# Three loads of expert weights and two splits at other places in the instruction order of a decoder layer

**Trace summary.** How to read it: one execution, slowest core, us unless ns; L and a number is a source line. 1 busy time by engine, 2 the same in 40 slices (tenths; PEclk the granted TensorE clock), 3 DMA queues, 4 the chain that set the end, 5 groups by cost and what they waited for, 6 DMA issues and landing times.

```text
span 329.4 us, 9723 instructions; the slowest of 8 cores (324.4 to 329.4 us)
## 1 busy us (share of the span) xinstructions
PE 303.3 (92%) x3252; PEld 248.7 (75%) x3252; DVE 261.2 (79%) x623; ACT 189.2 (57%) x457; POOL 246.0 (75%) x496
## 2 busy tenths in 40 slices
PE   7987488888999999989999999999999999999993
PEld 2665356766888888967988889788888887888772
DVE  5895476896888798868898878898787879966873
ACT  2441455675886675864766577664736766554320
POOL 8449638798999899985689886996668976774321
PEclk9999779999999999999999999999999999999999
DMA  6699945755658446155465253555202233200001
GB/s 170 194 224 197 218 122 141 216 138 158 170 161 221 131 123 159 45 156 153 130 188 150 73 149 97 142 138 158 67 1 54 76 90 85 64 4 34 1 16 48
DMA packets 48728, 40.02 MB, mean 122 GB/s; under 512 B 6832, under 2 KB 46120, under 8 KB 48680
## 3 DMA queue, kind: packets, MB, share of 16 engines
q1 hardware_dynamic: 47592, 39.16, 44.8%
q10 hardware_dynamic: 1088, 0.26, 0.4%
HBM read 11.65 MB, written 2.10 MB: 42 GB/s over the span
## 4 chain that ended last, share of the span: by engine, by line
PE 71%; DMA 8%; issue 5%; DVE 5%; SPq 3%; ACT 3%; POOL 2%; ACTq 0%; POOLq 0%; DVEq 0%
PE bank_l L760 12%; PE bank_o L695 9%; PE bank_t L681 8%; PE bank_s L657 8%; PE bank_l L779 6%; PE bank_l L621 5%; DMA stack_q<-negmax_T 4%; PE bank_l L723 4%; PE bank_s L723 4%; PE bank_o L704 4%; PE bank_l L634 2%; PE bank_x L711 2%; DMA stack_q<-part_q 2%; DVE negmax L983 2%; PE bank_x L769 2%
## 5 line engine op out<-in xcount | busy, mean ns | idle before, releaser
L983 DVE TENSOR_REDUCE negmax<-bank_s 128x4 f32<-128x512 f32 x128 | 85.0, 683 | 23.3 <-PE bank_s L657 22.6
L900 ACT ACTIVATE probs<-bank_t 128x512 f32<-128x512 f32 x128 | 73.9, 599 | 27.5 <-PE bank_t L681 16.7
L1210 POOL TENSOR_SCALAR_AFFINE_SELECT probs<-probs 128x512 f32<-128x512 f32 x64 | 42.3, 677 | 11.5 <-ACT probs L900 11.2
L695 PE MATMUL bank_o<-probs,val 128*32 128x128 f32 x1024 | 38.5, 281 | 0.4 <-POOL probs L1210 0.4
L1215 POOL TENSOR_SCALAR_AFFINE_SELECT probs<-probs 128x256 f32<-128x256 f32 x64 | 28.9, 452 | 13.0 <-ACT probs L900 12.8
L1234 POOL TENSOR_TENSOR rstd<-vareps,mhalf 128x1 f32<-128x1 f32 x48 | 28.3, 589 | 4.0
L779 PE MATMUL bank_l<-wo_sb,hid 128*128 128x256 f32 x128 | 30.6, 382 | 0.7 <-ACT hid L948 0.7
L695 PEld LDWEIGHTS bank_o<-probs,val 128*32 128x32 f32 x1024 | 25.5, 110 | 7.6 <-issue 3.4
L657 PE MATMUL bank_s<-stack_k,stack_q 124*128 124x128 bf16 x256 | 23.7, 223 | 6.5 <-DVE negmax L983 2.2
L621 PE MATMUL bank_l<-xT_hl,wqkv_hl 128*128 128x256 f32 x192 | 28.1, 292 | 1.2 <-POOL xT_hl L1260 1.2
L1231 POOL TENSOR_SCALAR vareps<-meanvar 128x1 f32<-128x1 f32 x48 | 11.6, 242 | 22.9 <-DVE meanvar L1023 22.8
(11 more groups left out here) (104 smaller groups left out, 735.7 us busy)
## 6 DMA issues: line engine op xcount, KB each, us to landing
stack_q<-part_q SPq DMA_DIRECT2D x48, 128.0 KB, 2.5
stack_k<-part_k SPq DMA_DIRECT2D x48, 128.0 KB, 2.6
stack_ctx<-part_ctx SPq DMA_DIRECT2D x48, 128.0 KB, 2.4
stack_x<-part_x SPq DMA_DIRECT2D x96, 64.0 KB, 2.0
xT_sb<-in_xT SPq DMA_DIRECT2D x8, 256.0 KB, 4.0
ctxT_sb<-in_ctxT SPq DMA_DIRECT2D x8, 256.0 KB, 4.3
ctxtok_sb<-in_ctx_tok SPq DMA_DIRECT2D x8, 256.0 KB, 3.5
xtok_sb<-in_x SPq DMA_DIRECT2D x8, 256.0 KB, 3.9
```

Of the source, the lines that this page charges most:

```text
L695: mm = pe.matmul(bank_o[VW * a:VW * a + VW, u * P:(u + 1) * P], val[:, k % 4, HPU * u + a, :], probs[:, u, a, :], start=True, stop=True, t ...
L900: act.activation(probs[:, u].rearrange("p a n -> p (a n)"), bank_t[u % 2][:], ACT.Exp, scale=SCALE).then_inc(exped[i], 1)
L983: dve.tensor_reduce(negmax[i][:, HPU * u:HPU * (u + 1)], bank_s[u % 2][:].rearrange("p (a n) -> p a n", a=HPU), AX_X, ALU.max, negate=True ...
L1210: pool.affine_select(out=pr, in_=pr, compare_op=ALU.is_ge, fill=0.0, base=0, pattern=[[0, HPU], [-1, P]], channel_multiplier=1).then_inc(m ...
```

**Starting point.**

| | before |
|---|---|
| median of 3 runs | 334.35 us |
| the profiled execution's own time | 331.28 us |
| its span, slowest core | 329.4 us |
| spans of the 8 cores | 324.4 to 329.4 us |
| granted clock of the 8 cores | 0.978 to 0.995 |
| TensorE matmul busy | 303.3 us (92%) |
| VectorE busy | 261.2 us (79%) |
| GpSimd busy | 246.0 us (75%) |
| ScalarE busy | 189.2 us (57%) |
| DMA | 40.02 MB, mean 122 GB/s |

**Computes.**

```python
x = layernorm(x + attn(x, w_qkv, b_qkv, w_out, b_out))          # softmax over j >= i
x = layernorm(x + xattn(x, ctx, ctx, W_proj, b_proj))           # softmax over |i - j| <= 64
# experts: top 2 of 8 by x @ gate_w, weights by softmax
u = einsum('bnd,edr->bner', x, Wu);  v = einsum('bnd,edr->bner', x, Wv)
Y = einsum('bner,erd->bned', silu(u) * v, Wo)
x = layernorm(x + sum over the two chosen experts of w * Y)
```

**Change tried.** Only turns change. The load (n, half) is of w_u for n = 0 and of w_v for n = 1. Three of the six halves are issued at other turns. The first half of w_u (turn 20) and both halves of w_o (448, 467) stay.

```diff
-    ("load_expert_weights", 1, 0): (67,),
-    ("load_expert_weights", 0, 1): (72,),
+    ("load_expert_weights", 1, 0): (264.5,),
+    ("load_expert_weights", 0, 1): (234.5,),
     ("load_constants", 1): (90,),
-    ("load_expert_weights", 1, 1): (128,),
+    ("load_expert_weights", 1, 1): (269.5,),
...
-    ("split_expert_weights", 0): (116,),
+    ("split_expert_weights", 0): (347.5,),
     ("add_value_bias",): (168,),
-    ("split_expert_weights", 1): (171,),
+    ("split_expert_weights", 1): (378.5,),
```

**Predicted.** The prediction took DMA engines as the limit in the start-up and TensorE from about 80 us. Its terms, -3.2 + 0.9 + 0.5 + 0.8 = -1.0 us, gave 333.35 us, stated as 333.4 us, range 331.3 to 335.4.

**After the run.** Slower: a run takes 1.1% more time than it did.

| | before | after |
|---|---|---|
| median | 334.35 us (5 runs) | 337.42 us (5 runs) |
| ratio after/before, 95% interval | | 1.0111 [1.0071, 1.0150] |
| the profiled execution's own time | 331.28 us | 336.49 us |
| its span, slowest core | 329.4 us | 334.6 us (core 4) |
| spans of the 8 cores, their mean | 324.4 to 329.4, 327.5 us | 328.6 to 334.6, 332.9 us |

The account below looks back on a forecast made before the run.

Parts of the forecast that it names:

- TensorE is the limit from about 80 us on: From about 80 us TensorE was taken as the limit, so what counts is how early the kernel gets there.
- Three loads less in the start-up: Start-up, DMA-bound: without three 256 KB loads the second small transfer of the maxima lands earlier, 3.0 us gained.
- The splits leave the start-up: Start-up, VectorE: removing the splits at 27 and 41.5 us was claimed to gain 0.2 us.
- w_u's half: Just ahead of the last parts of stack_k and stack_q: issue and transfer together cost 0.9 us.
- w_v's halves: Around the second load of x tokens at 62.65 us: 1.0 us of issues, 0.5 us reaching the chain.
- The late splits: Between maxima at about 74 to 84 us: 3.8 us of splits, some 0.8 us reaching TensorE after gaps.
- The case against: Second stage of stacks as DMA-bound as the first: +2.1 us, 336.4 us; slower was given 0.30.

**Why the prediction of 1.0 us faster was wrong.**

The kernel became 3.7 us slower (ratio 1.0111, 1.0071 to 1.0150), outside the range of 331.3 to 335.4 us. Main cause: the two splits of expert weights, put between the row maxima of the second attention stage. With the splits alone at their new turns and all loads as before, the kernel was 3.4 us slower (ratio 1.0103, 1.0066 to 1.0140). The late loads alone cost 1.4 us (1.0042, 1.0000 to 1.0084; the expert weights were not split in that kernel). The two add to more than the measured 3.7 us, within their intervals.

Two marks divide the kernel below: the first scores of x1 (the first matmul of the second attention, at 67.9 us before, mean of the cores) and the first expert matmul (at 101 us). Stage times are from one execution of each kernel.

- **TensorE is the limit from about 80 us on, so only the arrival there counts.** Right from the first expert matmul on: from there to the end the cores take 226.2 us before and 226.5 us after. Too early at 80 us: the wait of TensorE behind the second split ended at 79 to 85 us in the changed kernel.
- **Three loads less in the start-up, 3.0 us gained.** Right mechanism, too large. The second small transfer of the maxima landed at 38.6 us in place of 40.7; the first transposed scores came 1.5 us earlier on average, and 1.9 us with the loads alone moved. I had counted the small transfer as standing behind all bulk bytes. The Trainium skill ("DMA: Bandwidth & Descriptors", section "Queues, rings and completion order") says that a DMA engine takes turns between its queue rows packet by packet, by which a small transfer on ScalarE's row need not wait for all of SyncE's backlog. The trace fits that (on the slowest core of each kernel both waits shrank, by 0.5 and 1.8 us, for up to 3.75 us of bulk taken away) but doesn't isolate it.
- **The splits leave the start-up, 0.2 us gained.** Probably undersized, and in the change's favour: with the splits alone moved, the first scores of x1 came at 65.3 us in place of 67.9. But this is one execution, the fastest of its ten, and about 1 us of the 2.7 goes with a higher granted clock up to that mark (0.967 in place of 0.953). In the changed kernel no such gain is left, for the next point.
- **w_u's half 0.9 us, w_v's halves 0.5 us.** Both were undersized in the changed kernel. TensorE waited 0.9 to 1.8 us on each core for the last part of the queries, which stands right behind w_u's half; before, three cores waited 0.9 to 1.1 us and the others under 0.8. With w_v's halves moved behind the first stacks of x1, so that w_u's half stood there alone, six cores still waited 0.85 to 1.45 us. Then the stacks of x1, behind w_v's halves, landed a median 3.9 us after issue on core 4, where it had been 2.0 us (mean of the cores: 3.8 and 2.4), and seven of eight cores waited 1.1 to 2.6 us ahead of the first scores of x1. With the splits late and the loads early no core waits over 0.5 us there. By the first scores of x1 the changed kernel is 1.2 us behind the kernel before. The gains of the start-up are spent on waiting for data that now come later.
- **The late splits, 3.8 us of work of which 0.8 us reaches TensorE.** This step failed. I subtracted idle time found anywhere in the stage from the splits' length. But VectorE works through a fixed list, and 347.5 and 378.5 are not where it idles: right behind each split stands a maximum that frees one of the two PSUM banks that the scores are written to, and TensorE, also in a fixed order, stops at the next instruction that needs that bank, with ready work behind it. On core 4 TensorE waited 2.15 and 1.89 us with the splits alone late, and 1.99 and 1.19 us in the changed kernel. The stretch from the first scores of x1 to the first expert matmul grew by 4.0 us in both, 33.3 to 37.3 us, in place of 0.8. In the kernel with the splits alone late, TensorE's idle time is 2.2 us of that: its two waits, less a wait for stacks of x1 (mean 1.2 us) that the kernel before has there. The rest is the next point.
- **The clock** was in no term. After the wait of 2.15 us the granted clock was at its lower level (1.2 in place of 2.4 GHz): the next projections took 2.04 and 1.56 us in place of 1.13 and 0.95 us on that core before, 1.5 us more. It fell on seven of eight cores in that stretch, with the splits alone late and in the changed kernel alike, and on two before. The one core in each where it didn't fall took 35.5 and 35.3 us, the others 36.6 to 38.8; before, the six cores without a low clock there took 32.2 to 33.6. So with the clock up, the splits cost that stretch about 2.5 us, and about 1.5 us of the mean of 4.0 goes with the clock (estimates from these rows). The mean granted clock of the whole kernel was 0.982 over the five executions of the changed kernel and 0.983 over the ten with the splits alone late, against 0.988 for the kernel before.
- **The case against, +2.1 us** (1.5 us of issue and all 3.8 us of splits come back, 3.2 us gained), had the right sign. It too took the splits at their bare length and saw neither the clock nor the waits ahead of x1.

What the place of the splits is worth: moved on into VectorE's gaps, with early loads, they cost 2.1 us (1.0063, 1.0024 to 1.0101) and lengthen that stretch by 1.8 us in place of 4.0, with the granted clock at 0.99 in place of 0.94. In the stretch the two are apart on nearly all cores (34.8 to 35.8 us against 35.5 to 38.8); the kernel's times, 2.1 and 3.4 us, have overlapping intervals. With the late loads as well the kernel is still 3.0 us slower. One split alone, that of w_v, cost 0.8 us with an interval that holds zero, since TensorE waits for a DMA at that moment anyway (1.42 us).

What stays open: which of the three loads costs how much. With w_v's halves moved behind the first stacks of x1 the ratio was 1.0012 against 1.0042, with overlapping intervals. w_u's split alone at its new turn was not run, so how the 3.4 us divide between the two splits isn't shown. How much the clock alone takes was read from rows and from cores with and without the fall, and not tested by a run. The stages of single executions don't add up to the ratios: with the splits alone late they give 1.8 us in place of 3.4, in the changed kernel 5.5 us in place of 3.7.

**What to carry to other kernels.**

Idle time of an in-order engine absorbs extra work only at the very place where the engine idles. Look at the instruction behind the insertion: if it frees a buffer that another engine waits for, up to the whole length of the insertion reaches that engine, and a lower clock may come on top. And a gain at the start is worth only as much as the next input allows: before counting it, check that what the engine needs next isn't made later by the same change.

**What the runs showed of the hardware.**

- VectorE and GpSimd hold each other up. GpSimd's subtraction on 128x16 took 0.22 us alone and 1.20 us while VectorE's split ran (74.66 us in the changed kernel). VectorE's subtraction of 128x1024 took 1.22 to 1.23 us there, but 2.07 us under GpSimd's mask and part_k. The Trainium skill ("GPSIMD Engine Reference", section "Specifications") has the two share their SBUF interfaces, with contention from VectorE instructions with two SBUF inputs; the split's subtraction has two, and the trace agrees. The split's cast was stretched too, 1.08 us against 0.69, under the same part_k.
- The granted clock often fell to its lower level (1.2 in place of 2.4 GHz) behind a wait of TensorE of about 2 us, but not each time. With the splits alone late, the projection behind the wait of 2.15 us took 2.04 us, against 1.13 on that core before; the wait of 1.89 us later in the same trace was not followed by a fall, nor was the one of 1.99 us on core 3 of the changed kernel, where the projection took 1.10 us.
